# A six-stage graph network on eight cores: the mean subtracted on VectorE in two of four normalisations

## The diff under test

In normalisations 1 and 3, DVE subtracts the mean of x in one operation over the chain's four graphs (xc1, xc3), and PE transposes that. The relu is applied where ACT copies the transposed tile out of PSUM, and for normalisation 1 also in the DVE operation that forms the remainder. The factor 1/std is not applied to h: it is positive and belongs to one node, so it is applied where ACT copies the products with the weights out of PSUM (z0 to z3, wh), since there the node is the partition. For that, the copy wh is split into one instruction per graph. The ACT steps h1, h301 and h323, the POOL steps nb1 and nb3, and the negation of the mean in these two normalisations fall away. Each engine leaves out a wait for a semaphore value that it has already waited for. The table PLAN has new starts in nearly all rows, of which the diff keeps a few.

```diff
@@ -37,6 +37,8 @@
 ALPHA = 0.2
 MASKED = -float(2 ** 100)
 I, F, G, O = range(4)
+
+CENTRED = ("1", "3",)
 
 
 
@@ -84,9 +86,9 @@
     },
     "front": {
         "pe": ["outb", "inb", "hT", "in", "gates", "out", "h1T", "z0", "z1", "z2", "z3", "sem"],
-        "act": ["h0", "hT", "tanh", "u1", "h1", "h1H", "z0", "z1", "z2", "z3", "h2"],
-        "dve": ["st0", "ag0", "ve0", "gz", "g", "e", "u", "x1", "st1", "ag1", "ve1", "h1L", "x1d", "x2", "st2", "ag2", "ve2"],
-        "pool": ["rs0", "nb0", "rs1", "nb1", "rs2", "nb2"],
+        "act": ["h0", "hT", "tanh", "u1", "h1H", "z0", "z1", "z2", "z3", "h2"],
+        "dve": ["st0", "ag0", "ve0", "gz", "g", "e", "u", "x1", "st1", "ag1", "xc1", "ve1", "h1L", "x1d", "x2", "st2", "ag2", "ve2"],
+        "pool": ["rs0", "nb0", "rs1", "rs2", "nb2"],
     },
     "gcn": {"pe": ["q", "w0", "w1", "w2"], "act": ["qH", "hin"], "dve": ["qL", "y0", "y1", "hinL"]},
     "lstm": lstm_names("lstm"),
@@ -94,9 +96,9 @@
     "last": lstm_names("last"),
     "att": {
         "pe": ["h", "hT01", "hT23", "wh01", "wh23", "z", "aT01", "aT23", "num01", "num23"],
-        "act": ["h301", "h323", "hT01", "hT23", "wh01", "wh23", "p01", "p23", "aT01", "aT23"],
-        "dve": ["x3", "st3", "ag3", "ve3", "ee", "lr", "n0", "nm", "r01", "out01", "r23", "out23"],
-        "pool": ["wh1", "rs3", "nb3"],
+        "act": ["hT01", "hT23", "wh01", "wh23", "p01", "p23", "aT01", "aT23"],
+        "dve": ["x3", "st3", "ag3", "xc3", "ve3", "ee", "lr", "n0", "nm", "r01", "out01", "r23", "out23"],
+        "pool": ["wh1", "rs3"],
     },
 }
 
@@ -109,171 +111,169 @@
...
-            "h1T": (21972, 27570, 33637, 43622), "z0": (24140, 30308, 36375, 45665),
+            "out": (11832, 15816, 20248, 26319), "h1T": (21574, 27177, 32290, 40967),
-            "x3": (133078, 117498, 123118, 127723), "st3": (133801, 118303, 123923, 128565),
-            "r01": (145732, 139614, 143166, 143935), "out01": (145926, 139808, 143360, 144129),
-            "r23": (146436, 140318, 144008, 144639), "out23": (146630, 140512, 144712, 145222),
+            "x3": (131466, 116119, 121916, 126060), "st3": (132191, 117643, 122714, 126858),
+            "out01": (143129, 140096, 142418, 140698), "r23": (143645, 140612, 143020, 141214),
+            "out23": (144247, 141300, 143731, 141902),
...
@@ -285,6 +285,18 @@
              for stage, steps in PLAN[engine].items() for step, starts in steps.items()
              for c, start in enumerate(starts)]
     return [entry[1:] for entry in sorted(order, key=lambda entry: entry[0])]
+
+
+class Waits:
+
+
+    def __init__(self, engine):
+        self.engine, self.met = engine, {}
+
+    def wait_ge(self, semaphore, value):
+        if self.met.get(id(semaphore), 0) < value:
+            self.engine.wait_ge(semaphore, value)
+            self.met[id(semaphore)] = value
 
 
 def graph_layers_kernel(nc, x, graph, gate_cols, rows, sem_gcn_w, wih_t, whh_t, lstm_b, att_w, out):
@@ -507,7 +519,8 @@
                 sp.wait_ge(out_stored[c], 32)
 
         @block.gpsimd
-        def _(pool):
+        def _(engine):
+            pool = Waits(engine)
             g = nc.gpsimd
 
             def scale(c, graphs):
@@ -581,7 +594,8 @@
             run("pool", {"const": const, "front": front, "att": att})
 
         @block.vector
-        def _(dve):
+        def _(engine):
+            dve = Waits(engine)
             v = nc.vector
 
             def stats(src, c, graphs):
@@ -594,10 +608,18 @@
                     ins = v.bn_aggr(mv[c][:, b, :], st[c][:, b, :])
                 return ins
 
+            def variances(c, graphs):
+                of = span_of(graphs)
+                return v.tensor_scalar(ve[c][:, 0, of], mv[c][:, of, 1], EPS, None, ALU.add)
+
             def mean_and_var(c, graphs):
                 of = span_of(graphs)
                 v.tensor_scalar(ve[c][:, 1, of], mv[c][:, of, 0], -1.0, None, ALU.mult)
-                return v.tensor_scalar(ve[c][:, 0, of], mv[c][:, of, 1], EPS, None, ALU.add)
+                return variances(c, graphs)
+
+            def centre(src, c):
+                return v.tensor_tensor(h[c][:, :, :], src[c][:, :, :], mv[c][:, :, 0:1].to_broadcast([P, GB, P]),
+                                       ALU.subtract)
 
             def norm_stats(what, tag, stage, src, c, done):
                 graphs = graphs_of(tag, c)
@@ -614,7 +636,7 @@
                     aggregates(c, graphs).then_inc(done, 1)
                 if what == "ve":
                     dve.wait_ge(*after(stage, "dve", c, "ag" + tag))
-                    mean_and_var(c, graphs).then_inc(done, 1)
+                    (variances if tag in CENTRED else mean_and_var)(c, graphs).then_inc(done, 1)
 
             def const(step, c, done):
                 if step in ("W3H", "W4H"):
@@ -720,9 +742,13 @@
                         dve.wait_ge(*after("front", "dve", c, "x" + tag))
                     norm_stats(what, tag, "front", (xin, x1, x2)[int(tag)], c, done)
 
+                if step == "xc1":
+                    dve.wait_ge(*after("front", "dve", c, "ag1"))
+                    centre(x1, c).then_inc(done, 1)
                 if step == "h1L":
                     dve.wait_ge(*after("front", "act", c, "h1H"))
-                    v.tensor_tensor(flat(hL[c]), bankB[c][:, :], flat(hH[c]), ALU.subtract).then_inc(done, 1)
+                    v.scalar_tensor_tensor(out=flat(hL[c]), in0=bankB[c][:, :], scalar=0.0, in1=flat(hH[c]),
+                                           op0=ALU.max, op1=ALU.subtract).then_inc(done, 1)
                 if step == "x1d":
                     dve.wait_ge(*after_const("dve", "dr"))
                     dve.wait_ge(*after("front", "act", c, "z3"))
@@ -844,6 +870,9 @@
                     dve.wait_ge(*after("att", "pe", c, "h"))
                     v.scalar_tensor_tensor(out=flat(x3[c]), in0=bankA[c][:, :], scalar=0.5, in1=flat(x2[c]),
                                            op0=ALU.mult, op1=ALU.add).then_inc(done, 1)
+                if step == "xc3":
+                    dve.wait_ge(*after("att", "dve", c, "ag3"))
+                    centre(x3, c).then_inc(done, 1)
                 if step in ("st3", "ag3", "ve3"):
                     if step == "st3":
                         dve.wait_ge(*after("att", "dve", c, "x3"))
@@ -883,7 +912,8 @@
             run("dve", {"const": const, "front": front, "gcn": gcn, "lstm": lstm, "pair": pair, "last": last, "att": att})
 
         @block.scalar
-        def _(act):
+        def _(engine):
+            act = Waits(engine)
             a = nc.scalar.activation
 
             def normed_relus(dst, src, c, graphs):
@@ -916,12 +946,12 @@
                     a(WihH[:, p - 1, :], WihT[:, p - 1, :], ACT.Copy).then_inc(done, 1)
 
             def front(step, c, done):
-                if step in ("h0", "h1", "h2"):
+                if step in ("h0", "h2"):
                     normed_relu(h, (xin, x1, x2)[int(step[1])], "front", c, step[1], done,
                                 graphs_of(step[1], c))
                 if step == "h1H":
                     act.wait_ge(*after("front", "pe", c, "h1T"))
-                    a(flat(hH[c]), bankB[c][:, :], ACT.Copy).then_inc(done, 1)
+                    a(flat(hH[c]), bankB[c][:, :], ACT.Relu).then_inc(done, 1)
                 if step == "u1":
                     act.wait_ge(*after("front", "pe", c, "in"))
                     act.wait_ge(*after("front", "dve", c, "g"))
@@ -936,9 +966,10 @@
                     a(gt[c][:, :, :], gz[c][:, :, :], ACT.Tanh, scale=0.5).then_inc(done, 1)
                 if step in ("z0", "z1", "z2", "z3"):
                     b = int(step[1])
+                    act.wait_ge(*after("front", "pool", c, "rs1"))
                     act.wait_ge(*after("front", "pe", c, step))
-                    a(hw[c][:, :, b, :], (bankA, bankB)[b % 2][c][:, 0:3 * P].rearrange("p (k n) -> p k n", k=3), ACT.Copy
-                      ).then_inc(done, 1)
+                    a(hw[c][:, :, b, :], (bankA, bankB)[b % 2][c][:, 0:3 * P].rearrange("p (k n) -> p k n", k=3), ACT.Copy,
+                      scale=rs[c][:, b:b + 1]).then_inc(done, 1)
 
             def gcn(step, c, done):
                 if step == "qH":
@@ -1003,15 +1034,16 @@
 
                 pair, what = step[-2:], step[:-2]
                 R, b0 = (bankA, 0) if pair == "01" else (bankB, 2)
-                if what == "h3":
-                    normed_relu(ah, x3, "att", c, "3", done, range(b0, b0 + 2))
                 if what == "hT":
                     act.wait_ge(*after("att", "pe", c, step))
-                    a(ahT[c][:, b0:b0 + 2, :], as_b(R[c])[:, b0:b0 + 2, :], ACT.Copy).then_inc(done, 1)
+                    a(ahT[c][:, b0:b0 + 2, :], as_b(R[c])[:, b0:b0 + 2, :], ACT.Relu).then_inc(done, 1)
                 if what == "wh":
                     act.wait_ge(*after("att", "pe", c, step))
-                    a(wh[c][:, b0:b0 + 2, 0:P + 2], R[c][:, 0:2 * (P + 2)].rearrange("p (b k) -> p b k", b=2),
```

(52 more changed lines are left out.)

## What the kernel has to compute

```python
h = jnp.maximum(_layernorm(x, axis=-1), 0.0)          # normalisation 0
x = x + _L0_gnn_ref(h, adj, adj, ...)
h = jnp.maximum(_layernorm(x, axis=-1), 0.0)          # normalisation 1
x = x + _L1_gnn_ref(h, L1_gnn_W, adj, L1_gnn_bias)
h = jnp.maximum(_layernorm(x, axis=-1), 0.0)          # normalisation 2
x = x + _L2_gnn_ref(h, adj, ...)
h = jnp.maximum(_layernorm(x, axis=-1), 0.0)          # normalisation 3
x = x + _L3_gnn_ref(h, adj, L3_gnn_W, L3_gnn_a)

# what stands behind normalisation 1:  h @ W[k], then the parts of adj
h = jnp.einsum('bjf,kfo->kbjo', x, W)
# what stands behind normalisation 3:
Wh = jnp.einsum('bnf,fo->bno', h, W)
e = s1[:, :, None] + s2[:, None, :]                   # s1 = Wh @ a1, s2 = Wh @ a2
attention = jax.nn.softmax(where(adj == 0, -inf, leaky_relu(e)), axis=-1)
h_prime = jnp.einsum('bij,bjo->bio', attention, Wh)
```

## Where the time went without the edit

| | |
|---|---|
| time, median of 2 runs | 154.26 us (154.26 to 154.27) |
| the profiled execution's own time | 154.0 us |
| its span, slowest of 8 cores | 152.3 us (151.1 to 152.3) |
| PE busy | 142.2 us (93%), 904 matmuls |
| DVE busy | 134.9 us (89%), 457 instructions |
| ACT busy | 117.8 us (77%), 319 instructions |
| POOL busy | 33.0 us (22%), 56 instructions |
| chain that ended last | PE 54%, ACT 19%, DVE 14%, DMA 4% |

### Profiler output for the unedited kernel

One profiled execution on the slowest core, in us unless ns is written; L12 is line 12 of the kernel. 1 busy time (PEld: TensorE's weight loads), 2 busy tenths in 40 slices (PEclk: granted clock), 3 DMA queues, 4 the chain that ended last, 5 costly groups with the idle time before them and its releaser, 6 DMA issues.

```text
span 152.3 us, 2893 instructions; the slowest of 8 cores (151.1 to 152.3 us)
## 1 busy us (share of the span) xinstructions
PE 142.2 (93%) x904; PEld 118.3 (78%) x904; DVE 134.9 (89%) x457; ACT 117.8 (77%) x319; POOL 33.0 (22%) x56
## 2 busy tenths in 40 slices
PE   5999989999999999999999989989999999889991
PEld 2356655766869968999899979979989999677681
DVE  2787999999998897979999999899897998998993
ACT  3256997989796839987987865755979899999980
POOL 2533373035364934003000000000000033123000
PEclk9999999999999999999999999999999999999999
DMA  3748820000000000000000000000000000000125
GB/s 109 189 125 228 286 91 2 0 0 0 2 0 4 0 0 2 0 4 0 0 0 4 0 2 2 0 0 4 0 0 4 0 0 0 4 2 2 34 75 166
DMA packets 7183, 5.12 MB, mean 34 GB/s; under 512 B 768, under 2 KB 6144, under 8 KB 7168
## 3 DMA queue, kind: packets, MB, share of 16 engines
q1 hardware_dynamic: 7168, 4.94, 11.4%
HBM read 3.89 MB, written 1.05 MB: 32 GB/s over the span
## 4 chain that ended last, share of the span: by engine, by line
PE 54%; ACT 19%; DVE 14%; DMA 4%; SPq 3%; issue 2%; POOL 2%; DVEq 0%; POOLq 0%; ACTq 0%
PE bank L1150 12%; PE bank L1158 11%; PE bank L1152 11%; ACT h L891 7%; DMA xin<-in_x 4%; PE bank L1164 4%; ACT z L956 3%; DVE st L589 3%; PE bank L1108 3%; PE bank L1139 2%; PE bank L1144 2%; PE bank L1117 2%; SPq L484 2%; DVE u L744 2%; ACT z L1018 2%
## 5 line engine op out<-in xcount | busy, mean ns | idle before, releaser
L956 ACT ACTIVATE z<-bank,gb 128x128 f32<-128x128 f32 (+3 forms) x102 | 42.2, 463 | 10.6 <-PE bank L1158 8.9
L515 POOL TENSOR_TENSOR rs<-ve,half 128x4 f32<-128x4 f32 (+1 forms) x17 | 17.2, 1010 | 47.0 <-DVE ve L600 43.7
L1150 PE MATMUL bank<-hH,WihH 128*128 128x256 f32 (+2 forms) x72 | 21.9, 323 | 0.0
L1152 PE MATMUL bank<-hH,WihL 128*128 128x256 f32 (+2 forms) x72 | 20.5, 299 | 0.0
L891 ACT ACTIVATE h<-x,nb,rs 128x128 f32<-128x128 f32 x48 | 19.9, 483 | 0.5 <-POOL nb L519 0.5
L1158 PE MATMUL bank<-hL,WihH 128*128 128x256 f32 (+2 forms) x72 | 17.4, 306 | 0.0
L1150 PEld LDWEIGHTS bank<-hH,WihH 128*128 128x128 f32 x72 | 13.6, 189 | 1.1 <-issue 0.2
L1152 PEld LDWEIGHTS bank<-hH,WihL 128*128 128x128 f32 x72 | 13.6, 189 | 0.6 <-issue 0.2
L1164 PE MATMUL bank<-e,WhhT 128*128 128x128 f32 x96 | 12.5, 277 | 0.2
L1158 PEld LDWEIGHTS bank<-hL,WihH 128*128 128x128 f32 x72 | 11.6, 188 | 1.4 <-DVE hL L779 0.5
L1164 PEld LDWEIGHTS bank<-e,WhhT 128*128 128x128 f32 x96 | 11.6, 191 | 0.6 <-DVE e L819 0.6
(11 more groups left out here) (157 smaller groups left out, 391.9 us busy)
## 6 DMA issues: line engine op xcount, KB each, us to landing
xin<-in_x SPq DMA_DIRECT2D x8, 128.0 KB, 4.0
WihT<-in_wih_t SPq DMA_DIRECT2D x1, 1024.0 KB, 13.7
out<-xin SPq DMA_DIRECT2D x8, 128.0 KB, 1.8
WhhT<-in_whh_t SPq DMA_DIRECT2D x1, 768.0 KB, 11.7
rows_bc<-in_rows SPq DMA_DIRECT2D x1, 320.0 KB, 9.6
mats<-in_sem_gcn_w SPq DMA_DIRECT2D x1, 320.0 KB, 11.5
graph_t<-in_graph SPq DMA_DIRECT2D x1, 256.0 KB, 4.0
attW<-in_att_w SPq DMA_DIRECT2D x1, 64.0 KB, 9.8
```

The source lines that it names most:

```text
L515: return g.tensor_tensor(rs[c][:, of], ve[c][:, 0, of], half[:, of], ALU.pow)
L956: return a(dst, src, ACT.Tanh, bias=gb[:, p - 1, which:which + 1], scale=(1.0 if which == G else 0.5) * (1.0 if p == 1 else 0.5))
L1150: mm_(dst, high[:, which * P:(which + 1) * P], xH, start=which in opens, stop=False, skip_group_check=True)
L1152: ins = mm_(dst, low[:, which * P:(which + 1) * P], xH, start=False, stop=False, skip_group_check=True)
```

## Measured

Change in run time: +0.97%.

The kernel after takes 155.67 us (median of 11 runs, 155.34 to 156.64) against 154.26 us (153.69 to 156.15, 10 runs): 1.0097 of the time before, 95% interval 1.0071 to 1.0123. It became about 1.5 us slower.

The account below looks back on a forecast made before the run. TensorE was taken to set the pace mid-kernel, with short dependent steps of four chains sharing nearly full engines in front and attention stages. 154.26 - 1.1 (front) - 1.1 (end) = 152.1 us, range 150.0 to 153.9 us.

Parts of the forecast that it names:

- Repeated waits and the new order count as nothing: Whole kernel: leaving out repeated waits and the new order of steps were counted as nothing in the forecast time.
- The front wins 1.1 us, which passes through the TensorE stages as an earlier start: Front stages: shorter chains and less ScalarE work against 2.1 us more on nearly full VectorE, counted as 1.1 us won.
- The end wins 1.1 us, held down by 3.3 us of VectorE idle time: Attention stage: with 3.3 us of VectorE idle and 2.1 us added work, at most 1.2 us won, counted as 1.1.
- The path of the last chain becomes 2.7 us shorter: Last chain's normalisation: one subtraction of 0.686 us replaces steps of 3.35 us, making its path 2.7 us shorter.
- ScalarE loses 13.3 us: Normalisations 1 and 3: 32 of 48 activations, busy for 13.3 us, leave ScalarE, half of that in the front.
- The strongest way to the other side: VectorE truly limits the front, its 2.1 us land whole in the path, the end gains nothing: 156.4 us; no separate chance.

## Afterwards

### Why the prediction was wrong

The prediction was 152.1 us, faster by 2.2 us; the kernel became slower by 1.5 us, to 155.67 us. The main cause is the order in the new table, in a place that has nothing to do with the two normalisations: POOL forms the remainders of three weight matrices (the low parts of weights that are split in two) while VectorE needs SBUF for the LSTM steps, and VectorE stands still for 3.0 us. With only these, a fourth such subtraction and the copies that feed them moved to where POOL is idle, the new kernel takes 153.21 us, 0.9926 of the time before. By the ratios to the time before (1.0097 and 0.9926 of 154.3 us) that is 2.6 us less than as it was given. With the three and their copies moved late in the old kernel, that one takes 157.10 us against 154.60 us.

By the same ratios the forecast was off by 3.7 us. The order of the set-up steps, counted as nothing, is 2.6 us of that. The other 1.1 us is a win in the front that did not come: with the set-up steps moved, the kernel is 0.0074 of 154.3 us = 1.1 us faster than before (0.7 to 1.5), where 2.2 us were forecast, and the end accounts for 0.9 us of it.

Point by point:

- *Repeated waits and the new order count as nothing.* This is the step that failed. The half on the waits was right: alone in the old kernel their removal gives 154.40 against 154.60 us. The half on the order was given no reason and was wrong in both signs. The late remainders cost 2.6 us. The order of the other steps is worth more than that: the new arithmetic in the old order takes 158.83 us, in the new one without the late remainders 153.21 us, so 5.6 us less.
- *The front wins 1.1 us, which passes through the TensorE stages as an earlier start.* This failed too: it won nothing that can be seen. With the remainders out of the way the pair stage, the third LSTM window, starts at 83.4 us (median of eight cores), and at 83.0 us in the old kernel. VectorE was busy 9.66 of 10.00 us from 20 to 30 us; 2.1 us more work for it comes out as about its own length in the old order (the new arithmetic in normalisation 1 alone takes 157.41 us against 155.09 us), and the new order gave that back. The last chain did leave the front 3.0 us earlier in the kernel as given. But from 50 to 84 us TensorE is busy 34.00 of 34.00 us in the old kernel and 33.95 us with the remainders moved, so what counts, as we read it, is how much of its work is done by 50 us, and that did not grow: 224 to 233 matmuls on the eight cores of the old kernel, 220 to 226 with the remainders moved. One hold was left in the front, 0.94 us by POOL on the last chain's residual after layer 0; what the front would win without it was not tested.
- *The end wins 1.1 us, held down by 3.3 us of VectorE idle time.* From the last x3 (the residual that enters the attention stage) to the end of the span it is 16.0 us instead of 16.8 us, and 151.6 - 135.7 = 15.9 us with the remainders moved: 0.8 to 0.9 us. The size was nearly right. That VectorE's idle time sets it was not shown: of the 16.0 us VectorE was busy 13.42, so it still had 2.6 us to spare. The win holds for the new order only; with the old order of steps the same arithmetic in normalisation 3 alone took 157.24 to 159.74 us in four runs against 155.09 us.
- *The path of the last chain becomes 2.7 us shorter.* The subtraction takes 0.685 us as estimated. But the 3.35 us of the old steps ran to the end of the relu of all four graphs, and the old kernel transposed the first two graphs before that. Up to the transpose the path became 1.9 us shorter for the first two graphs and 2.7 us for the others.
- *ScalarE loses 13.3 us.* It lost 7.6 us: the factor 1/std made the copies of z and wh 3.1 us longer in all, which was left out, and overlap of neighbouring instructions is the rest.
- *The strongest way to the other side: VectorE full, 2.1 us on the path, 156.4 us.* It is what the arithmetic does in the old order's front. It is not what made this kernel slow: there the three holds by POOL did.

The account by the ratios, each times 154.3 us: leaving out waits -0.1 us, which is within the noise; the new arithmetic in the old order +4.5 us; the rest of the new order -5.5 us; the late remainders +2.6 us. They give the measured +1.5 us by construction, since each is the difference of two neighbouring runs; the sum is no further evidence. Which of the other steps' new places is worth the 5.5 us was not looked into.

### What to carry to other kernels

A new order is part of the change: when a diff moves every start in a table, look at what stands beside what, set-up work above all, because work on an otherwise idle engine need not be free. Here four subtractions on POOL delayed VectorE where it worked in SBUF and not where it read PSUM; with them at 44 to 54 us instead of 56 to 84 us the kernel was 2.6 us faster.

Work moved from a less busy engine to a full one can cost its whole length unless the order is made anew for it: here 2.1 us of VectorE work in the front came out as about 2.3 us (157.41 against 155.09 us). When a kernel has both in one diff, run the new arithmetic in the old order, and the new order with one group of steps put back. Here the first alone would have blamed the arithmetic for 4.4 us, and the second alone would have hidden that cost.

Where one engine is busy without a gap for a long stretch, as TensorE is here from 50 to 84 us, an earlier end of one chain ahead of it (3.0 us here) need not come out behind it. Count what that engine has done by the start of the stretch.

### What the runs showed of the hardware that was not expected

VectorE and POOL exclude each other on some operations and not on others, and the trace shows which. Held until POOL's 512-column subtraction ended: a subtraction with two SBUF inputs (1.64 us for 0.69), a scalar_tensor_tensor with two SBUF inputs (1.49 for 0.42), and a cast from SBUF to SBUF with one input (1.41 for 0.42). The three ended 0.54, 0.29 and 0.29 us after POOL. Not held: operations that read one operand from PSUM (0.69 us as always). A held operation is shown as busy and not as idle, so that VectorE's busy time was 138.0 us with the three holds and 135.5 us without them.

POOL is held too: one subtraction took 2.20 us from 82.00 us (1.28 us at 65.17), where VectorE's subtraction with two SBUF inputs began at 82.24 us and kept its 0.85 us, and then VectorE's next operation waited for POOL in turn. Spans on POOL are rough, so the order in which they got in is inferred.

POOL's power of 128 x 4 does not hold VectorE for its 1.01 us. In the kernel after it ran from 43.30 to 44.31 us:

```profile
43.30 1.01 POOL L528 TENSOR_TENSOR rs<-ve,half 128x4 f32<-128x4 f32 x1 [0.70 <-DVE ve L613]
```

and VectorE, with two SBUF inputs, began inside it and was not lengthened (0.74 us is the median of its form):

```profile
43.92 0.74 DVE L755 SCALAR_TENSOR_TENSOR x<-z,diag,x 128x512 f32<-128x512 f32 x1
```

In the kernel before the same operation took 1.18 us when it began inside a 512-column subtraction of POOL (52.34 us).

The page "SBUF — State Buffer" of the Trainium skill, section "Who interferes with whom", has the pair held for the whole instruction; for this small operation the measurement differs, taken by its span in the profile, and the measurement decides.

A factor from SBUF on an activation out of PSUM was not free either: the copies of 384 columns went from 486 to 580 ns.
